# States summed by accumulating transposes on TensorE, token half by token half, in a decoder stack on eight cores

### What is the reference?

```python
# first layer, attention: 16 heads of 16, causal, 4 batches of 256 tokens
attn = softmax(where(causal, einsum('bhsd,bhtd->bhst', q, k) / sqrt(D), NEG_INF))
out = einsum('bhst,bhtd->bhsd', attn, v)
x = x + bitlinear(out, w_o)
# first layer, scan over the tokens, for each channel and each of 16 states
dA = exp(d[..., None] * A)
state = state * dA + (d * u)[..., None] * b[:, None, :]
y = einsum('bdn,bn->bd', state, c)
...
y = y + D[None, :, None] * x          # x: the convolved inputs u
y = y * silu(z)                       # z: layernorm of the residual
x = x + swapaxes(y, 1, 2)
```

### What does the change do?

The loop goes over all 16 states of the first token half and then over those of the second. Y is no longer kept in SBUF by channel: TensorE adds each product of state and C into two PSUM banks by eight accumulating fp32 transposes, which begins with the transposed D*u, and ScalarE copies each half's sum out once. GpSimd multiplies columns 0 to 351 of 512 of each read-out, with rows of C that a DMA spreads, and VectorE columns 352 to 511 (from slot 29 on, all 512). States are kept in two buffers. VectorE splits the maxima into bf16 parts, and one ScalarE copy is left of four. Both parts of the transposed scores use one bank. The second token half of DTU is multiplied on GpSimd. After the loop the gates (silu of z) are transposed on TensorE, and VectorE multiplies in token order and adds; before, the gated product was transposed.

```diff
-KT0_BANK, KT1_BANK, O_BANK, C_BANK = 2, 3, 4, 5
+KT_BANK, O_BANK, C_BANK = 2, 4, 5
+Y_BANKS = (0, 3)
 DECAY_BANKS = (6, 7)
-SCORE_BANKS = ((1, 0), (KT1_BANK, KT0_BANK))
+SCORE_BANKS = ((1, C_BANK), (KT_BANK, Y_BANKS[1]))
+MX_AT = 448
+C_SPLIT = 29
+CUT = 352
...
+        DU = Y[:].rearrange("p k n -> p (k n)").rearrange("p (h k n) -> p h k n", h=2, k=KD)
+        YT = Y[:].rearrange("p k n -> p (k n)").rearrange("p (b n) -> p b n", b=B)
...
+        ST = [w.rearrange("p (k n) -> p k n", k=KD) for w in (scratch[:, 0:KD * 2 * S], XNT[:, 1, :])]
...
+            def c_row(m):
+                half, i = m // NS, NS + m % NS
+                if m >= 2:
+                    sp.wait_ge(ev("cp"), m - 1)
+                sp.dma_start(CROW[:, m % 2, 0:CUT], rows_b[i:i + 1, half * 512:half * 512 + CUT].broadcast_to([P, CUT])
+                             ).then_inc(ev("crow%d" % (m % 2)), 16)
...
-            def sum_states(m):
-                pool.wait_ge(ev("cm"), CREDIT + m + 1)
-                pool.wait_ge(ev("y_acc"), CREDIT + m)
-                ys = Y[:, :, m % 2 * 512:m % 2 * 512 + 512]
-                pool.tensor_tensor(ys, ys, PROD[:, m % 2].rearrange("p (k b) l -> p k (b l)", k=KD), ALU.add
-                                   ).then_inc(ev("y_acc"), 1)
-            pool.wait_ge(ev("dt_sum"), KD)
-            half = slice(TOK // 2, TOK)
-            pool.tensor_tensor(DTU[:, 0, half], DT[:, 0, half], U[:, 0, half], ALU.mult).then_inc(ev("dt_ready"), 1)
+            def read_out(m):
+                pool.wait_ge(ev("crow%d" % (m % 2)), 16 * (m // 2 + 1))
+                pool.wait_ge(ev("scan"), CREDIT + m + 1)
+                if m >= 2:
+                    pool.wait_ge(ev("yt_mm"), m - 1)
+                pool.tensor_tensor(
+                    PROD[:, m % 2].rearrange("p (k b) l -> p k (b l)", k=KD)[:, :, 0:CUT], ST[m % 2][:, :, 0:CUT],
+                    CROW[:, m % 2, 0:CUT].unsqueeze(1).broadcast_to([P, KD, CUT]), ALU.mult
+                ).then_inc(ev("cp"), 1)
             pool.wait_ge(ev("dt_first"), 1)
             scan_inputs(0)
-            pool.wait_ge(ev("dt_ready"), 2)
             scan_inputs(1)
-            pool.wait_ge(ev("y_init"), 1)
+            half = slice(TOK // 2, TOK)
+            own(pool.tensor_tensor(DTU[:, :, half], DT[:, :, half], U[:, :, half], ALU.mult))
             for m in range(2 * NS):
-                sum_states(m)
+                if m < C_SPLIT:
+                    read_out(m)
...
-                half, i = m % 2, m // 2
+                half, i = m // NS, m % NS
...
-            def max_parts(g, j):
-                if j == 0:
-                    act.wait_ge(ev("mx"), GP * (g + 1))
-                    act.activation(MXR[:], MX[:, g % 2].unsqueeze(2).broadcast_to([P, 2, 3, 2 * GP]), ACT.Copy
-                                   ).then_inc(ev("mr"), 1)
-                act.wait_ge(ev("t_mm"), 3 * g + j + 1)
-                act.activation(MR[PART:PART + 6 * GP, g % 2, :], bank[O_BANK][PART:PART + 6 * GP, 0:S], ACT.Copy).then_inc(ev("mr"), 1)
+            def max_parts(g):
+                act.wait_ge(ev("t_mm"), g + 1)
+                act.activation(MR[PART:PART + 6 * GP, g % 2, :], bank[O_BANK][PART:PART + 6 * GP, 0:S], ACT.Copy
+                               ).then_inc(ev("mr"), 1)
...
+            def y_out(half):
+                act.wait_ge(ev("yt_mm"), NS * (half + 1))
+                for j in range(2):
+                    act.activation(YT[:, 2 * half + j, :], bank[Y_BANKS[j]][:], ACT.Copy).then_inc(ev("y_out"), 1)
...
+                    if 1 <= s <= 27:
+                        exponentials(s, 0)
                     if turnover:
-                        max_parts(g, 0)
+                        max_parts(g)
...
+                if m == NS:
+                    y_out(0)
...
+            y_out(1)
...
+                own(ins)
+                if g:
+                    dve.wait_ge(ev("t_mm"), g)
+                own(dve.tensor_copy(MXR[:, :, 0, :], MX[:, g % 2]))
+                own(dve.tensor_tensor(MX[:, g % 2], MX[:, g % 2], MXR[:, :, 0, :], ALU.subtract))
+                own(dve.tensor_copy(MXR[:, :, 1, :], MX[:, g % 2]))
+                dve.tensor_tensor(MXR[:, :, 2, :], MX[:, g % 2], MXR[:, :, 1, :], ALU.subtract).then_inc(ev("mx"), 1)
...
-                dve.wait_ge(ev("cm"), CREDIT + m)
-                dve.tensor_tensor_scan(ST.rearrange("p g l -> p (g l)"), decays[:], DBU[:, m % 2], 0.0,
+                if m == 1:
+                    dve.wait_ge(ev("v_mm0"), 4)
+                if m >= 2:
+                    dve.wait_ge(ev("cm"), CREDIT + m - 1)
+                    dve.wait_ge(ev("cp"), min(m - 1, C_SPLIT))
+                dve.tensor_tensor_scan(ST[m % 2].rearrange("p k n -> p (k n)"), decays[:], DBU[:, m % 2], 0.0,
...
+                cut = CUT if m < C_SPLIT else 0
                 dve.wait_ge(ev("c_mm"), m + 1)
                 dve.wait_ge(ev("scan"), CREDIT + m + 1)
-                dve.wait_ge(ev("y_acc"), CREDIT + m - 1)
+                if m >= 2:
+                    dve.wait_ge(ev("yt_mm"), m - 1)
                 dve.tensor_tensor(
-                    PROD[:, m % 2].rearrange("p (k b) l -> p k b l", k=KD),
-                    ST.rearrange("p (k b) l -> p k b l", k=KD),
-                    bank[C_BANK][:].rearrange("p (b l) -> p b l", b=2).unsqueeze(1).broadcast_to([P, KD, 2, S]), ALU.mult
+                    PROD[:, m % 2].rearrange("p (k b) l -> p k (b l)", k=KD)[:, :, cut:], ST[m % 2][:, :, cut:],
+                    bank[C_BANK][:, 0:512 - cut].unsqueeze(1).broadcast_to([P, KD, 512 - cut]), ALU.mult
                 ).then_inc(ev("cm"), 1)
...
+            def gate(batches):
+                for b in batches:
+                    dve.wait_ge(ev("gate_t"), b + 1)
+                    dve.tensor_tensor(gt[:, b], YT[:, b], bank[GATE_BANKS[b]][:], ALU.mult).then_inc(ev("gated"), 1)
+                dve.wait_ge(ev("gated"), batches[-1] + 1)
             def add_gated(batches):
                 for b in batches:
-                    dve.wait_ge(ev("gated_t"), b + 1)
                     ins = dve.tensor_tensor(X[:, 2 * b:2 * b + 2, :], X[:, 2 * b:2 * b + 2, :],
-                                            bank[GATED_BANKS[b]][:].rearrange("p (t e) -> p t e", t=2), ALU.add)
+                                            gt[:, b].rearrange("p (t e) -> p t e", t=2), ALU.add)
...
+            gate(range(B // 2))
             add_gated(range(B // 2))
             pool_root(sums(halves[0]), 0, 4)
+            gate(range(B // 2, B))
...
-            def max_rows(g, j):
-                pe.wait_ge(ev("mr"), 4 * g + j + 1)
+            def max_rows(g):
+                pe.wait_ge(ev("mx"), GP * (g + 1))
                 for qt in range(2):
-                    ins = mm(bank[O_BANK][PART:PART + 6 * GP, qt * P:(qt + 1) * P], MXR[:, qt].rearrange("p r n -> p (r n)"), identf[:],
-                             qt == 0, qt == 1 and j == 0)
-                if j:
-                    ins = mm(bank[O_BANK][PART:PART + 6 * GP, 0:S], LESS[:], MR[:, g % 2, :], False, True)
+                    ins = mm(bank[O_BANK][PART:PART + 6 * GP, qt * P:(qt + 1) * P],
+                             MXR[:, qt].rearrange("p r n -> p (r n)"), identb[:], qt == 0, qt == 1)
                 ins.then_inc(ev("t_mm"), 1)
...
+            def scores_t1(s):
+                t, w, u, r = s % GP, s // GP % 2, s % 2, s // 2 % 4
+                pe.wait_ge(ev("exp0"), 2 * s + 1)
+                kt1 = bank[KT_BANK][:, 0:2 * P].rearrange("p (j q) -> p j q", j=2)
...
             def c_rows(m):
+                half, cut = m // NS, CUT if m < C_SPLIT else 0
                 pe.wait_ge(ev("cm"), CREDIT + m)
...
+                mm(bank[C_BANK][:, 0:512 - cut], SEL[:, NS + m % NS, :], BC[:, half * 512 + cut:half * 512 + 512]
+                   ).then_inc(ev("c_mm"), 1)
...
+            def sum_states(m):
+                half = m // NS
+                if m % NS == 0:
+                    pe.wait_ge(ev("y_init"), 1)
+                    if half:
+                        pe.wait_ge(ev("y_out"), 2)
+                    for t in range(4):
+                        for k in range(KD):
+                            pe.matmul(bank[Y_BANKS[t // 2]][:, t % 2 * D + k * P:t % 2 * D + (k + 1) * P],
+                                      DU[:, half, k, t * P:(t + 1) * P], identf[:], start=t % 2 + k == 0, stop=False,
+                                      is_transpose=True)
+                pe.wait_ge(ev("cm"), CREDIT + m + 1)
+                pe.wait_ge(ev("cp"), min(m + 1, C_SPLIT))
+                prod = PROD[:, m % 2].rearrange("p (k b) l -> p k (b l)", k=KD)
+                for t in range(4):
+                    for k in range(KD):
+                        ins = pe.matmul(bank[Y_BANKS[t // 2]][:, t % 2 * D + k * P:t % 2 * D + (k + 1) * P],
+                                        prod[:, k, t * P:(t + 1) * P], identf[:], start=False,
```

(119 more changed lines are left out.)

129 lines of the change are left out of this document (54 added, 75 removed).

### What did one profiled run look like?

How to read it: one execution, slowest core, us unless ns; L and a number is a source line. 1 busy time by engine, 2 the same in 40 slices (tenths; PEclk the granted TensorE clock), 3 DMA queues, 4 the chain that set the end, 5 groups by cost and what they waited for, 6 DMA issues and landing times.

```text
span 432.7 us, 5694 instructions; the slowest of 8 cores (423.4 to 432.7 us)
## 1 busy us (share of the span) xinstructions
PE 370.7 (86%) x1970; PEld 245.2 (57%) x1970; DVE 304.7 (70%) x555; ACT 239.6 (55%) x445; POOL 226.6 (52%) x187
## 2 busy tenths in 40 slices
PE   5998856887968797876889898989899989999997
PEld 2442433454645455544453456866697877966665
DVE  0799999799999989999887879878622146324221
ACT  3768945456765765665656659864452346513111
POOL 8272988879999989999742754760000000000000
PEclk8799778688999888999788788878886788888887
DMA  8803556534446532444000310016861500000000
GB/s 219 289 4 102 165 175 181 166 91 105 132 116 194 139 97 98 124 120 145 2 1 2 109 85 2 0 48 230 302 227 68 195 2 2 0 2 0 0 0 14
DMA packets 16414, 42.75 MB, mean 99 GB/s; under 512 B 2521, under 2 KB 7650, under 8 KB 14978
## 3 DMA queue, kind: packets, MB, share of 16 engines
q1 hardware_dynamic: 16386, 42.39, 30.9%
HBM read 37.99 MB, written 4.39 MB: 98 GB/s over the span
## 4 chain that ended last, share of the span: by engine, by line
PE 37%; DVE 10%; ACT 4%; POOL 2%; issue 1%; ACTq 0%; DVEq 0%
PE bank L1415 25%; PE decays L1415 6%; PE decays L1794 1%; PE bank L1753 1%; DVE rm L1269 1%; PE bank L1884 1%; PE bank L1731 1%; DVE X L1213 1%; PE decays L1955 1%; POOL ny L572 1%; ACT XN L771 1%; PE bank L1682 1%; DVE stats L1010 1%; DVE XNT L1044 1%; DVE XN L1243 1%
## 5 line engine op out<-in xcount | busy, mean ns | idle before, releaser
L552 POOL TENSOR_TENSOR Y<-Y,PROD 128x1024 f32<-128x1024 f32 x32 | 75.7, 2364 | 12.2 <-DVE PROD L1165 10.6
L542 POOL TENSOR_TENSOR scan_mem<-DTU,QTC 128x1024 f32<-128x1024 f32 x32 | 76.2, 2381 | 0.6 <-DVE DTU L1135 0.6
L1157 DVE TENSOR_TENSOR_SCAN DA<-decays,scan_mem 128x1024 f32<-128x1024 f32 x32 | 73.0, 2281 | 1.1 <-ACT decays L711 0.5
L572 POOL TENSOR_TENSOR ny<-nv,halves_down 128x4 f32<-128x4 f32 (+1 forms) x8 | 7.2, 903 | 106.4 <-DVE nv L1019 106.3
L711 ACT ACTIVATE decays<-UD,A 128x510 f32<-128x510 f32 x64 | 41.5, 680 | 24.5 <-DVE DA L1157 21.4
L1165 DVE TENSOR_TENSOR PROD<-DA,bank 128x1024 f32<-128x1024 f32 x32 | 39.1, 1222 | 5.5 <-PE bank L1415 2.9
L1415 PE MATMUL bank<-PRT,ATTN 128*17 128x256 f32 (+1 forms) x256 | 28.6, 348 | 13.6 <-DVE XN L1177 8.1
L1415 PE MATMUL bank<-KST,QST 128*128 128x128 f32 (+1 forms) x128 | 28.8, 340 | 9.6 <-DMA KST<-k_parts 5.2
L1415 PEld LDWEIGHTS bank<-KST,QST 128*128 128x128 f32 x128 | 22.4, 218 | 17.3 <-issue 12.0
L1415 PE MATMUL bank<-QST,KST 128*128 128x512 f32 x64 | 30.1, 470 | 0.9 <-ACT MR L723 0.5
L1415 PEld LDWEIGHTS bank<-PRT,ATTN 128*17 128x17 f32 x256 | 12.2, 99 | 29.4 <-ACT PRT L733 20.5
(11 more groups left out here) (351 smaller groups left out, 916.0 us busy)
## 6 DMA issues: line engine op xcount, KB each, us to landing
QTC<-rows_b SPq DMA_DIRECT2D x16, 512.0 KB, 4.4
QST<-q_parts SPq DMA_DIRECT2D x64, 64.0 KB, 2.0
KST<-k_parts SPq DMA_DIRECT2D x16, 256.0 KB, 3.5
WEA<-we_dram SPq DMA_DIRECT2D x4, 768.0 KB, 9.4
WQ<-wq_dram SPq DMA_DIRECT2D x1, 2048.0 KB, 8.3
UD<-wo_dram SPq DMA_DIRECT2D x1, 2048.0 KB, 10.4
X<-x_dram SPq DMA_DIRECT2D x1, 1024.0 KB, 8.0
QK<-w_dram SPq DMA_DIRECT2D x1, 1024.0 KB, 11.6
```

What stands on the lines that cost most here:

```text
L542: pool.tensor_tensor(DBU[:, half].rearrange("p (k n) -> p k n", k=KD), DTU[:, :, cs], BROW[:, i % 2, cs].unsqueeze(1).broadcast_to([P, KD, ...
L552: pool.tensor_tensor(ys, ys, PROD[:, m % 2].rearrange("p (k b) l -> p k (b l)", k=KD), ALU.add).then_inc(ev("y_acc"), 1)
L572: pool.tensor_tensor(ny[:, t0:t0 + tiles], nv[:, t0:t0 + tiles], halves_down[:, 0:tiles], ALU.pow).then_inc(ev("root"), 1)
L1157: dve.tensor_tensor_scan(ST.rearrange("p g l -> p (g l)"), decays[:], DBU[:, m % 2], 0.0, ALU.mult, ALU.add).then_inc(ev("scan"), 1)
```

### What were the times without the change?

| what | value |
|---|---|
| time, median of 2 runs | 432.77 us (432.58 to 432.95) |
| profiled execution: its own time, span of its slowest core | 434.39 us, 432.7 us |
| spans of the eight cores | 423.4 to 432.7 us |
| PE, DVE, ACT, POOL busy over the span | 86%, 70%, 55%, 52% |
| window 63.30 to 221.00 us (157.7 us): PE, DVE, ACT, POOL busy | 126.74, 147.31, 98.44, 145.53 us |
| mean granted TensorE clock in that window | 0.88 |

### Did it help?

Slower: a run takes 0.88% more time than it did.

Over 28 executions the changed kernel took 438.21 us in the median, against 433.46 us over 27 of the kernel before; the ratio is 1.0088 with a 95% interval of 1.0063 to 1.0114. The changed kernel is slightly slower, where 423.5 us had been forecast. The profiled execution took 436.09 us, and its slowest core spans 434.4 us.

What follows compares the result with a forecast made beforehand. VectorE and GpSimd, both nearly full, bound the loop; after the change all three engines end close together. 432.8 - 8 (regular slots) + 2 (last slots) - 3 (gates) = 424, slightly less with better packing: 423.5 us, between 414 and 433.

Steps and rivals of the forecast that it cites:

- VectorE's read-out shrinks, about 0.45 us: In the loop of 32 scan slots, VectorE's read-out goes from 1024 to 320 elements, 1.22 to 0.45 us, 0.77 less per slot.
- The split of the maxima: In the loop, the split moves to VectorE: about 0.9 us of short operations per four slots, 0.2 a slot.
- GpSimd's product: In the loop, GpSimd drops its 2.36 us sum and takes a product over 704 elements, 1.6 us, so 4.0 us.
- Eight transposes cost nearer 1.1 us, so that TensorE ends close to the others: In each slot, TensorE's eight fp32 transposes cost 1.4 us at most, nearer 1.1; TensorE reaches 4.1 us at full clock.
- 4.35 us a slot instead of 4.66, 8 us gained: Loop: engines at about 4.1 us plus waits between them give 4.35 us a slot; 0.31 over some 27 regular slots.
- Four sums in the last slots give back 2 us: Last slots, two pairs each, bound by TensorE and ScalarE: four sums there cost 2 us of the gain.
- The gates ahead of time gain 3 us: After the loop, transposing gates ahead instead of gated states takes transposes and two products off VectorE's path, 3 us gained.
- The way to the other side: Strongest rival: halved TensorE clock binds every slot, added work deepens it; slots return to 5 us, last ones lengthen, about 438 us.

### Why was the prediction wrong?

The forecast was 423.5 us, 9 us faster; 438.2 was measured, 0.9% slower.

**The main cause: the rows of C that GpSimd needs in SBUF.** Each of 29 slots has a DMA that spreads 352 words over 128 partitions. The forecast priced every engine's arithmetic and didn't price these transfers at all. With the rows loaded into one partition and nothing else changed, the kernel took 421.5 us against 436.5 on the same chip, so the transfers cost 15 us. Of these, 11 us show on the cores granted 0.91 or more of the clock (414.9 against 426.3 us in the mean). The other 4 us come with a pair of cores granted 0.88, which only the kernel with the transfers has in the executions compared; whether the transfers bring this about isn't shown. The transfers raise the DMA engines' share of the span (31% before, 39% after; on the chip of this experiment 41.5% with them, 34.2% without) and delay the loads of key operands, which take 3.8 to 4.4 us to land with them and 2.9 to 3.5 us without. TensorE's matmuls waited 2.0 us for key operands in 60 to 225 us before and 20.8 us after, 13.1 us of it ahead of the first scan, and GpSimd waited 22.2 us for its own rows.

**The second cause, missed as well: their place in one queue.** The third row of C and the rows of B for slots 4 and 5 stand behind the wait for all parts of the keys, so they were issued at 91 us; GpSimd waited 15.5 us and the first four slots took 32.2 us instead of 21.2. Another pair of rows, put ahead of the first operand loads, helped to delay the first scan by 6.4 us. With all these rows issued earlier or behind the first operand loads, as the data are needed, the first scan started at 59.0 us instead of 69.7; without the traffic of C this order took the time from 421.5 to 412.7 us. In the kernel before, putting one row of B as late cost 5 us on the cores granted 0.91 or more (413.6 against 408.7 us).

**"VectorE's read-out shrinks, about 0.45 us": right.** 0.49 us was measured. The split of the maxima, 0.9 us a group, took 0.8 us. GpSimd's product, forecast at 1.6 us, took 1.68.

**"Eight transposes cost nearer 1.1 us, so that TensorE ends close to the others": right.** 1.04 us at full clock (1.72 at the lower level). With two transposes instead of eight the time did not fall (431.9 against 429.2 us), but there the granted clock of the loop was lower as well, 0.81 to 0.93 instead of 0.93 to 0.97. What shows that the sum on TensorE doesn't bound the slots is that they took 4.43 to 4.46 us with all the transposes once the transfers of C were out.

**"4.35 us a slot instead of 4.66, 8 us gained": this step failed.** It is the sum over the engines' arithmetic without the transfers between them. Two slots without a wait for a transfer took 4.35 us each, but the 25 from the fifth to the 30th scan took 4.91 on average, 2.5 us more than before in all; without the traffic of C they take 4.43 to 4.46. The 4.66 was read from two slots; the mean over the same 25 slots before was 4.81, and GpSimd's two passes alone, 4.74 us by the forecast's own figures, exceed 4.66. So the mechanism is real: by an estimate from the kernel before with the late row (4.71) it is worth (4.71 - 4.43) x 22 = 6 us over the regular slots, and it was bought with more than that. The forecast had no term at all for the start of the loop, where 17.4 us were lost (6.4 up to the first scan, 11.0 in the first four slots).

**"Four sums in the last slots give back 2 us": right in size.** The two last slots were 1.8 us shorter, the way from the last scan to the last head 3.6 us longer, 1.8 together.

**"The gates ahead of time gain 3 us": right in sign.** 2.1 us in the profiles of before and after.

**The way to the other side, halved clock in every slot, about 438 us: the time was met by luck.** The forecast named 438 us for slots of 5 us and longer last ones. The 438.2 measured is something else: 20 us lost up to the 30th scan against 18 us won behind the loop, neither of them forecast. A lower clock does play a part on the slowest core. It was granted 0.78 in 100 to 160 us and took 122.8 us from the fifth to the 30th scan, where a core granted 0.97 in the same execution took 116.6. In the kernel with rows and loads moved, the granted clock was 0.50 for 6 us after a wait of 8.9 us for key operands; what else lowers it stays open.

**What made it look nearly even: the granted clock behind the loop.** The slowest core of the profile before has 0.76 to 0.81 from 300 us on, the one after 0.87 to 1.00, and this stretch with equal instructions is 18 us shorter. On the two chips of the experiments the kernel before took 413 to 417 us with most cores at 0.92 or more, 5% below the changed one (436.5). There the kernel before, with only one row put later, needed 164.4 us for the stretch behind the last add of gated states, at 0.94, and the changed kernel in the profile of the result 166.4 at 0.95, so the short stretch is no work of the change's instructions. The Trainium skill describes in TensorE: Matmul & The Clock Gate, section "Seeing it yourself", a peak-current limiter that takes a whole die to 13 sixteenths of the clock; the 0.81 of 340 to 380 us, on all four cores of the first die and on two of the second, agrees with that figure; the other two cores had 0.88 and 0.90 there. Whether the changed kernel avoids this state more often, or only met other conditions, stays open: issuing the rows of C earlier and leaving transposes out didn't bring the lower clock back, and no run tested more of it.

### What carries over to other kernels?

When work is moved to an engine that needs its operand in SBUF, count the transfer as part of the work: its bytes times the partitions, what it stands behind in its queue, and which loads with little slack stand behind it. A queue that waits on semaphores is a program like an engine's: list for each issue the time at which its wait ends and the time at which its data are needed. And compare the granted clock of stretches that a change doesn't touch before reading a gain or a tie from the total, and the clock of the slowest cores before reading a price from them.

### What did the runs show that had not been expected?

- 3834 packets, 10% of the bytes, cost 15 us of 436 on the slowest core and 11 us on the cores granted 0.91 or more, because they delay loads that were just in time: over the eight cores the key operands take 3.8 to 4.4 us to land with them and 2.9 to 3.5 us without, in the median of 110 to 200 us.
- A pause that is taken out of one place in such a loop comes back at the next load: with the fifth scan 12 us sooner, the seventh came 11 us after the sixth.
- After a wait of 8.9 us for a transfer the same products took 0.69 us instead of 0.42, at a granted clock of 0.50 for 6 us. Over 100 to 220 us the slowest core had 0.84 with the rows of C and 1.00 without; of the other seven cores with them one had 0.87 and six 0.94 to 1.00.
- Transposes left out of TensorE's work bought no time: the granted clock of the loop was 0.81 to 0.93 with two of eight and 0.93 to 0.97 with all.
- The same kernel took 433 us in the comparison of the result, with its cores granted 0.81 to 0.88 in the profile, and on the two chips of the experiments 413 to 417 us with most cores at 0.92 or more, and 426 to 433 us in 10 executions of 14, where two or more cores were granted 0.82 to 0.89.
